# Right-hand rows for a graph-attention kernel: one 96-row one-hot product per edge group in place of three 128-row ones, with the gathered rows of all four groups added on TensorE

## The diff under test

The right-hand rows are now loaded for each group by itself: 32 nodes with three bf16 parts each, stacked on 96 partitions (partition 3n + k holds part k of node n), 512 bytes a partition. The one-hot columns compare the offset with a table that holds each node number three times, so that one product over 96 partitions picks and adds all three parts. A quad so takes four window loads with four base registers in place of one. The edges' offsets are loaded, and the sums stored, for two quads at a time. TensorE adds the gathered rows of all four groups by the identity, and the VectorE addition is gone; the relu of groups 2 and 3 reads PSUM. A new semaphore releases the first relu after two groups. SyncE's loop over the quads is written out in full, and the scratch for dynamic DMA is set to 8192. The first stage makes a table of 704 bases in place of 176.

```diff
-LAST_BASE = (PAD - P) // SPAN
+STACK = 3 * SPAN
...
-    m.base = sb("xr_base", [1, QUADS], I32)
+    m.base = sb("xr_base", [1, SUBS], I32)
+    m.third = sb("third", [P, 1])
...
+    m.numbered = [ctx.enter_context(nc.semaphore(f"att_numbered{h}")) for h in range(2)]
...
-    m.xr = sb("e_xr", [P, 4, ROW3], BF16)
+    m.xr = sb("e_xr", [P, 4, G, DIM], BF16)
     m.used = [0, 0]
+
+
+def window_bases(nc, m, sp, k):
+
+    return nc.values_load_multi_w_load_instructions(m.base[0:1, k * G:k * G + G], engines=[sp.engine], min_val=0, max_val=PASSES - 1,
+                                                    skip_runtime_bounds_check_because="the table is clipped to this range where it is made")[1]
+
+
+def load_numbers(sp, m, k):
+
+    h = k // 2 % 2
+    numbers = m.d_rel[k * G:(k + 2) * G, :].rearrange("g e -> (g e)")
+    sp.dma_start(m.drow[0:STACK, 2 * h:2 * h + 2, :].rearrange("p q e -> p (q e)"), numbers.partition_broadcast(STACK)).then_inc(m.numbered[h], 16)
+
+
+def load_window(nc, sp, m, k):
+
+    parts = m.d_xr.rearrange("n (k c) -> (n k) c", k=3)
+    bases = window_bases(nc, m, sp, k)
+    for g in range(G):
+        sp.dma_start(m.xr[0:STACK, k % 4, g, :], parts[bass.ds(bases[g] * STACK, STACK), :]).then_inc(m.loaded[k % 4], 16)
...
-                dve.tensor_scalar(m.base[:, :], ps_base, float(LAST_BASE), None, ALU.min).then_inc(s["base"], 1)
+                dve.tensor_scalar(m.base[:, 0:half], ps_base[0], float(PASSES - 1), None, ALU.min).then_inc(s["base"], 1)
+                dve.tensor_scalar(m.base[:, half:SUBS], ps_base[1], float(PASSES - 1), None, ALU.min).then_inc(s["base"], 1)
+                dve.tensor_copy(m.third[0:STACK, :], ps_third)
...
-                dve.tensor_scalar(rel16[:, :, :], rel[:, :, :], -1.0, float(P), ALU.max, ALU.min).then_inc(s["tables"], 1)
+                dve.tensor_scalar(rel16[:, :, :], rel[:, :, :], -1.0, float(SPAN), ALU.max, ALU.min).then_inc(s["tables"], 1)
...
-            def load(q):
-                r = q.slot % 4
-                if q.since(4):
-
-                    sp.wait_ge(s["sel"], q.k - 3)
-                    sp.wait_ge(s["edges"], q.k - 3)
+            def load(k):
+                if k % 2 == 0:
+                    sp.wait_ge(s["sel"], k - 2)
+                    sp.wait_ge(s["edges"], k - 3)
                     settle(sp, m)
-                base = sp.value_load(m.base[0:1, bass.ds(q.k, 1)], min_val=0, max_val=LAST_BASE)
-                sp.dma_start(drow[:, r, :], m.d_rel[bass.ds(q.k * G, G), :].rearrange("g e -> (g e)").partition_broadcast(P)).then_inc(loaded[r], 16)
-                sp.dma_start(xr[:, r, :], m.d_xr[bass.ds(base * SPAN, P), :]).then_inc(loaded[r], 16)
-
-            def load_rows(q):
-                p = q.slot // RUN
-                if q.since(2 * RUN):
-
-                    sp.wait_ge(s["tops"], q.run - 1)
+                    load_numbers(sp, m, k)
+                else:
+                    sp.wait_ge(s["edges"], k - 3)
                     settle(sp, m)
-                subs = bass.ds(q.run * SUBS_RUN, SUBS_RUN)
-                sp.dma_start(rows[:, p, :], m.d_rows[subs, :].unsqueeze(0).to_broadcast([HEADS, SUBS_RUN, ROWS])).then_inc(s["rows"][p], 16)
-
-            def store(q):
-                r = q.slot % 4
-                sp.wait_ge(s["acc"], q.k + 1)
+                load_window(nc, sp, m, k)
+
+            def load_rows(run):
+                if run >= 2:
+                    sp.wait_ge(s["tops"], run - 1)
+                    settle(sp, m)
+                subs = m.d_rows[run * SUBS_RUN:(run + 1) * SUBS_RUN, :]
+                sp.dma_start(rows[:, run % 2, :], subs.unsqueeze(0).to_broadcast([HEADS, SUBS_RUN, ROWS])).then_inc(s["rows"][run % 2], 16)
+
+            def store(k):
+                h = k // 2 % 2
+                sp.wait_ge(s["acc"], k + 2)
                 settle(sp, m)
-                sp.dma_start(m.d_hist[bass.ds(q.k * P, P), :], flat(acc[:, r, :, :])).then_inc(stored[r], 16)
+                sp.dma_start(m.d_hist[k * P:(k + 2) * P, :].rearrange("(q p) c -> p q c", p=P),
+                             acc[:, 2 * h:2 * h + 2, :, :].rearrange("p q h c -> p q (h c)")).then_inc(stored[h], 16)
 
...
-            def quad(q):
-                if q.exists():
-                    if q.since(4):
-                        load(q)
-                    if q.at == 0:
-                        load_rows(q)
-                if not q.known() and q.at == 4:
-                    blank_slots(q)
-                if q.known() and QUADS - RING <= q.k < QUADS - RING + FOURS:
-                    reload(q.k - (QUADS - RING))
-                if q.since(STORE_LAG):
-                    store(q.ago(STORE_LAG))
-            over_quads(sp, quad, behind=STORE_LAG)
+            for k in range(QUADS + STORE_LAG):
+                if k < QUADS:
+                    if k >= 4:
+                        load(k)
+                    if k % RUN == 0:
+                        load_rows(k // RUN)
+                if RING <= k < QUADS - RING and k % RUN == 4:
+                    blank_slots(k // RUN - 2)
+                if QUADS - RING <= k < QUADS - RING + FOURS:
+                    reload(k - (QUADS - RING))
+                if k % 2 == 1 and k > STORE_LAG:
+                    store(k - STORE_LAG - 1)
             sp.wait_ge(m.prepared, 16 * BLANKS)
-            for r in range(4):
-                sp.wait_ge(stored[r], 16 * (QUADS // 4))
+            for h in range(2):
+                sp.wait_ge(stored[h], 16 * (QUADS // 4))
...
-                dve.wait_ge(loaded[r], (q.of(4) + 1) * 32)
+                dve.wait_ge(numbered[r // 2], (q.of(4) + 1) * 16)
                 if q.since(2):
                     dve.wait_ge(s["edges"], q.k - 1)
-                dve.tensor_scalar(sel[:, b, :], drow[:, r, :], m.lane[:, 0:1], None, ALU.is_equal).then_inc(s["sel"], 1)
-
-            def sum_edges(q):
+                dve.tensor_scalar(sel[0:STACK, b, :], drow[0:STACK, r, :], m.third[0:STACK, 0:1], None, ALU.is_equal).then_inc(s["sel"], 1)
+
+            def relus(q):
+
                 b = q.slot % 2
-                dve.wait_ge(s["edges"], q.k + 1)
-                dve.wait_ge(gathered[q.slot], (q.turn + 1) * 64)
                 if q.since(2):
                     dve.wait_ge(s["score"], q.k - 1)
-                dve.tensor_tensor(edge[:, b, 2:4, :], ps_edge[b][1][:, :].rearrange("p (g c) -> p g c", g=2),
-                                  xl[:, q.slot * G + 2:q.slot * G + 4, 0:DIM], ALU.add).then_inc(s["summed"], 1)
-
-            def relus(q):
-
-                b = q.slot % 2
+                dve.wait_ge(s["half"], q.k + 1)
                 dve.scalar_tensor_tensor(out=edge[:, b, 0:2, :], in0=ps_edge[b][0][:, :].rearrange("p (g c) -> p g c", g=2), scalar=0.0,
                                          in1=m.att_relu[:, :].unsqueeze(1).to_broadcast([P, 2, DIM]),
                                          op0=ALU.max, op1=ALU.mult).then_inc(s["relu"], 1)
-                dve.wait_ge(s["summed"], q.k + 1)
-                dve.scalar_tensor_tensor(out=edge[:, b, 2:4, :], in0=edge[:, b, 2:4, :], scalar=0.0,
-                                         in1=att_relu.unsqueeze(1).to_broadcast([P, 2, DIM]),
+                dve.wait_ge(s["edges"], q.k + 1)
+                dve.scalar_tensor_tensor(out=edge[:, b, 2:4, :], in0=ps_edge[b][1][:, :].rearrange("p (g c) -> p g c", g=2), scalar=0.0,
+                                         in1=m.att_relu[:, :].unsqueeze(1).to_broadcast([P, 2, DIM]),
                                          op0=ALU.max, op1=ALU.mult).then_inc(s["relu"], 1)
...
-                    dve.wait_ge(stored[r], q.of(4) * 16)
+                    dve.wait_ge(stored[r // 2], q.of(4) * 16)
...
-                if live:
-                    sum_edges(q)
...
             def edges(q):
                 r, b = q.slot % 4, q.slot % 2
-                pe.wait_ge(loaded[r], (q.of(4) + 1) * 32)
+                pe.wait_ge(loaded[r], (q.of(4) + 1) * 16 * G)
                 pe.wait_ge(s["sel"], q.k + 1)
                 if q.since(2):
-                    pe.wait_ge(s["summed"], q.k - 1)
                     pe.wait_ge(s["relu"], 2 * q.k - 3)
-                for g in (2, 3, 0, 1):
+                for g in range(G):
+                    if g == 2 and q.since(2):
+                        pe.wait_ge(s["relu"], 2 * q.k - 2)
                     out = ps_edge[b][g // 2][:, g % 2 * DIM:g % 2 * DIM + DIM]
-                    for part in range(3):
-                        last = pe.matmul(out, sel[:, b, g * P:g * P + P], xr[:, r, part * DIM:part * DIM + DIM],
-                                         start=(part == 0), stop=(part == 2 and g >= 2))
-                    if g < 2:
-                        if g == 0:
-                            pe.wait_ge(gathered[q.slot], (q.turn + 1) * 64)
-                        last = pe.matmul(out, m.ident[:, :], xl[:, q.slot * G + g, 0:DIM], start=False, stop=True)
```

(62 more changed lines are left out.)

8 lines of the change are left out of this document (2 added, 6 removed).

## The program it belongs to

```python
xl = (x @ W_l).reshape(N, HEADS, HEAD_DIM)
xr = (x @ W_r).reshape(N, HEADS, HEAD_DIM)
e = xl[src] + xr[dst]
e = jnp.where(e >= 0, e, NEG_SLOPE * e)
score = jnp.einsum('ehd,hd->eh', e, att)
m = jax.ops.segment_max(score, dst, num_segments=N)
m = jnp.where(jnp.isfinite(m), m, 0.0)
ex = jnp.exp(score - m[dst])
denom = jax.ops.segment_sum(ex, dst, num_segments=N)
alpha = ex / (denom[dst] + SM_EPS)
agg = jax.ops.segment_sum(alpha[:, :, None] * xl[src], dst, num_segments=N)
```

## The kernel as it stood

| what | value |
|---|---|
| time, median of 3 runs | 1404.67 us (1397.93 to 1417.42) |
| the profiled execution, its own time | 1402.6 us |
| its span in the profile | 1400.9 us |
| mean granted TensorE clock of the span | 0.916 |
| PE busy | 1128.2 us, 81% |
| VectorE (DVE) busy | 1082.7 us, 77% |
| ScalarE (ACT) busy | 836.8 us, 60% |
| GpSimd (POOL) busy | 816.0 us, 58% |

### Its profile

The page is one execution under the profiler, slowest core; times in us unless marked ns, Lnnn a source line. Parts: engine busy times, 40 slices in busy tenths (PEclk is TensorE's granted clock), DMA queues, the critical chain, the costliest instruction groups (busy, mean ns, idle before and its releaser), DMA issues. The chain is left out here.

```text
span 1400.9 us, 24939 instructions
## 1 busy us (share of the span) xinstructions
PE 1128.2 (81%) x5659; PEld 840.4 (60%) x5659; DVE 1082.7 (77%) x2307; ACT 836.8 (60%) x3252; POOL 816.0 (58%) x849
## 2 busy tenths in 40 slices
PE   6969788788887897788877778788977464899994
PEld 4438567666666675666756667666755363465652
DVE  7758998898988998879978898888995794034345
ACT  3421587787876887768966688767885232232330
POOL 6427476767766776667766766667770735013133
PEclk9979998999999999999999999999999775899997
DMA  7556587777877776777866776669741253344420
GB/s 201 157 170 181 147 201 196 202 192 206 210 184 205 206 204 185 186 195 200 205 173 184 206 196 188 190 178 276 206 103 46 69 185 136 100 142 135 135 81 16
DMA packets 167497, 237.47 MB, mean 170 GB/s; under 512 B 40112, under 2 KB 134017, under 8 KB 167406
## 3 DMA queue, kind: packets, MB, share of 16 engines
q1 hardware_dynamic: 123310, 130.22, 33.0%
q0 software_dynamic: 41216, 103.67, 28.6%
q10 hardware_dynamic: 2880, 2.66, 0.6%
HBM read 189.57 MB, written 48.91 MB: 170 GB/s over the span
## 5 line engine op out<-in xcount | busy, mean ns | idle before, releaser
L1084 POOL DMA_INDIRECT gathered_rows<-d_xl,e_idx x576 | 546.9, 950 | 251.0 <-issue 150.1
L1513 ACT ACTIVATE e_prod<-gathered_rows,e_prod 128x64 f32<-128x64 f32 x2728 | 670.3, 334 | 5.7
L1458 PE MATMUL bank<-e_prod,e_selt 128*128 128x260 f32 x1408 | 363.4, 403 | 33.2 <-ACT e_prod L1513 26.8
L1409 PE MATMUL bank<-gathered_rows,ident 128*128 128x256 f32 x704 | 233.8, 416 | 126.7 <-DMA gathered_rows<-d_xl,e_idx 123.2
L1458 PEld LDWEIGHTS bank<-e_prod,e_selt 128*128 128x128 f32 x1408 | 276.8, 202 | 90.8 <-ACT e_prod L1513 23.7
L1404 PE MATMUL bank<-e_xr,e_sel 128*128 128x256 bf16 x2112 | 297.9, 279 | 8.2 <-DVE e_sel L1150 8.2
L1404 PEld LDWEIGHTS bank<-e_xr,e_sel 128*128 128x128 bf16 x2112 | 208.7, 100 | 78.2 <-issue 15.1
L1175 DVE TENSOR_REDUCE e_score<-e_edge 128x16 f32<-128x1024 f32 x176 | 212.5, 1208 | 0.3
L1409 PEld LDWEIGHTS bank<-gathered_rows,ident 128*128 128x128 f32 x704 | 113.7, 203 | 148.3 <-DMA gathered_rows<-d_xl,e_idx 139.4
L1158 DVE TENSOR_TENSOR e_edge<-bank,gathered_rows 128x512 f32<-128x512 f32 x176 | 119.3, 678 | 72.5 <-PE bank L1409 72.0
L1084 POOL DMA_INDIRECT gathered_rows<-d_xl,src_cols x112 | 106.3, 949 | 61.0 <-issue 31.1
(11 more groups left out here) (315 smaller groups left out, 1061.6 us busy)
## 6 DMA issues: line engine op xcount, KB each, us to landing
e_xr<-d_xr SPq DMA_DIRECT2D x176, 192.0 KB
d_hist<-e_acc SPq DMA_DIRECT2D x176, 130.0 KB
e_drow<-d_rel SPq DMA_DIRECT2D x176, 128.0 KB
w_rows<-in_L_ffn_w_dram SPq DMA_DIRECT2D x16, 1024.0 KB, 7.4
gathered_rows<-d_xl,e_idx POOLq DMA_INDIRECT x576, 4.8
d_in<-lambda_w SPq DMA_DIRECT2D x18, 350.7 KB
e_rows<-d_rows SPq DMA_DIRECT2D x22, 192.5 KB
x_rows<-in_x_dram SPq DMA_DIRECT2D x8, 512.0 KB, 4.8
```

The lines of the kernel that those rows point to most:

```text
L1084: pool.indirect_dma_start(xl[:, q.slot * G + g, :], None, m.d_xl, bass.IndirectOffsetOnAxis(ap=column, axis=0)).then_inc(gathered[q.slot], 16)
L1409: last = pe.matmul(out, m.ident[:, :], xl[:, q.slot * G + g, 0:DIM], start=False, stop=True)
L1458: last = pe.matmul(ps_agg[b], selt[:, b, g, :], flat(prod[:, b, g, :, :]), start=(g == 0), stop=(g == G - 1))
L1513: last = act.activation(prod[:, b, g, h, 0:HEAD], xl[:, q.slot * G + g, h * HEAD:h * HEAD + HEAD], ACT.Copy, scale=prod[:, b, g, h, HEAD:H ...
```

## A guess before measuring

The prediction took GpSimd's gather issue, at least 5.0 us a quad, as the limit after VectorE's relief; 0.25 us over 176 quads gave 44 us, so 1404.7 - 44 = 1361 us, 8 times in 10 between 1328 and 1405 us.

## Measured

The kernel now needs 0.85% more time.

| what | before | after |
|---|---|---|
| time, median | 1406.67 us (42 runs, 1391.84 to 1423.34) | 1415.32 us (42 runs, 1405.78 to 1437.42) |
| ratio after / before | | 1.0085, 95% interval 1.0065 to 1.0105 |
| span of the profiled execution | 1400.9 us | 1420.2 us |
| VectorE busy in the span | 1082.7 us | 985.6 us |
| TensorE busy in the span | 1128.2 us | 1141.2 us |

The kernel became slower by 0.85%, a small difference that lies outside the measurement's uncertainty. It was forecast at 1361 us, with 1328 to 1405 us as the range. The two profiled executions lie 19.3 us apart, more than twice the 8.65 us between the medians, so what their rows differ by overstates the loss.

A forecast was written before the change was run, and what follows sets the result against it.

The forecast's parts named there:

- GpSimd's 5.0 us a quad as the floor: Edge stage: GpSimd issues a gather each 1.25 us, so a quad falls from 5.45 us to no less than 5.0.
- and so on VectorE: Edge stage: GpSimd's waits for ring places hang on each run's maxima and so on VectorE, relieved of 0.68 us a quad.
- a bit over half of 79 us: Edge stage, 176 quads: of at most 79 us, 44 us gained, at 5.2 us a quad, since run-end waits stay.
- TensorE even: Edge stage: TensorE's edges of a quad stay nearly even, 2.2 us before and 2.16 us after.
- grow from 1.2 to 2.2 us: Edge stage, TensorE: the work left after a late gather grows from about 1.2 to 2.2 us.
- the first relu starts early: Edge stage: the first relu starts after half of the work left behind a late gather.
- 384 packets of 512 bytes for 128 of 1536: Edge-stage loads: DMA loses some bytes of offsets and gains packets, held to be about even.
- The way to a slower kernel that the prediction named: Edge stage: four small window loads a quad delay gathers, TensorE loses 0.1 us a quad net, about 1422 us; no separate chance.
- TensorE's order being tied to the first group's gather: Edge stage, part of the slower case: TensorE waits on late gathers with its order tied to the first group; about 1422 us.

## Afterwards

### Why the prediction was wrong

**Main cause.** The edge stage is paced by GpSimd, which issues a gather each 1.25 us, 40.1 us for the 32 of a run, and then stands still for a ring place at the end of every run, 3.5 us in the kernel before, mean of 16 runs. That place comes free at the end of a loop: a late gather lands, TensorE does the edges of that quad, weighted sums and the next quad's edges, with two small products for the maxima queued behind them, VectorE works through its list from the one product to the subtraction of the maxima (3.2 us), ScalarE weighs. VectorE's addition of the gathered rows is not on this loop; at 13 of 14 run ends from 300 to 900 us VectorE was done with it and waited again, for TensorE's small product, so taking it away gave nothing. Leaving that addition out of the kernel before, so that the relu reads PSUM, left the time at 1409.3 us beside 1403.7 us: VectorE's busy time fell from 522.8 to 457.1 us in 600 us, and its waits for TensorE rose from 74.4 to 131.6 us. Moving the two small products up in TensorE's order, in the changed kernel, took GpSimd's wait for ScalarE from 84.3 to 38.0 us and the time from 1415.3 to 1360.6 us; the kernel before, timed beside it, took 1403.7 us.

**The step that failed.** The prediction rightly named GpSimd's 5.0 us a quad as the floor and saw that GpSimd waits for ring places which hang on the run's maxima. It then said "and so on VectorE", because VectorE was the fullest engine, 88 of 100 us. That step was argued from busy shares and not from what the maxima wait for. The timeline of the kernel before showed it: VectorE waited 5.20 us for the edges, added for 0.69 us, and then stood idle for another 2.11 us until TensorE had turned the carried maxima; only its 3.2 us of work behind that lie on the loop. From that step followed the forecast that a bit over half of 79 us would be gained, 44 us, a share for which no row was given; the measured gain was none, and the ratio is 1.0085.

**TensorE even.** The count was 2.2 us of edges a quad before and 2.16 us after, and that is close: TensorE's busy time from 300 to 900 us was 489.8 us before, 486.0 us after. But on the loop the part behind the landing counts. The prediction saw it grow from 1.2 to 2.2 us (2.05 us by its own terms, as the first group's one-hot product runs ahead of the wait) and then set it aside, since the first relu starts early. The relu is not what the loop waits for. In the changed kernel one quad took 3.35 us from the landing to the sums, at a clock that fell while it was at work: behind a wait of 4.32 us its first pair of float32 products took 0.70 us at a granted clock of 0.91, the last two 1.06 us each at 0.50, and the next quad's 0.60 us at 1.00. The added work costs: with TensorE adding the rows of all four groups, VectorE none, and the loads as before, the kernel measured 1.0062 times the time before (1.0031 to 1.0094); with the new window loads and products alone, 1.0018 (0.9969 to 1.0066). So the loss of 0.85% comes mostly with the additions on TensorE.

**Loads.** That 384 packets of 512 bytes for 128 of 1536 would be about even held as far as the runs tell: with the windows alone, loads and shorter products together made no difference that can be measured, and the DMA share fell from 0.74 to 0.72, in the whole change to 0.71, over 600 us. The way to a slower kernel that the prediction named, gathers delayed by small loads, does not show as a steady delay: where TensorE waited for the late quad's rows they came 7.2 us after their last issue before, 7.6 us with the windows alone and 6.6 us in the changed kernel. It had also named TensorE's order being tied to the first group's gather. The 1.0062 holds that tie and the added products together and does not tell them apart.

**Where the gain went.** It was hidden, not absent. With the two small products moved up in both kernels, the kernel before takes 1381.1 us (10 runs) and the changed one 1360.6 us (4 runs), timed side by side. The 20 us between them are what the change brings once the loop is shorter. How they split is open: with the windows and the moves the kernel took 1377.0 us, and depending on whether times or ratios to the kernel before are compared, the end of VectorE's addition accounts for 16 or 11 of the 20 us. No run shows where in a run's time it saves them.

**What stays open.** The 15.5 us that 21 runs lost in the changed kernel's profile agree with its links, which came to 19.5 us a run for 18.7 us, 0.8 us more; the timed medians differ by only 8.65 us. In the profile of the kernel with TensorE's additions alone 21 runs took 906.8 us, before 904.1, and its links add up to 18.7 us as before: the part from TensorE's first use of the late quad's rows to the subtraction grew from 8.4 to 10.4 us while those rows were taken up 2.0 us sooner after their issue. One profile of each is too little to place 9 us. Why gathers land late at the run ends was not tried: from the end of the last issue to TensorE's first use 6.9 us pass there in the kernel before, mean of 18 runs, while the median from issue to landing is 4.7 us. The Trainium skill, page "DMA: Bandwidth & Descriptors", section "Anatomy of one DMA — SWDGE (gpsimd) path", fits 2.0 us plus the bytes over 436,000 to one DMA on this path; for 128 rows of 260 float32 values, 1040 bytes, that is an estimate of 2.3 us. This case's gathers take longer, 4.7 us before and 4.1 us after, while other gathers and loads are in flight, and the measured figures decide.

### What to carry to other kernels

When an engine that issues at a fixed pace stands still once a round, follow that one wait back link by link before taking work off the fullest engine; work that is not a link of it buys only more waiting. Small products on which such a loop hangs belong ahead of bulk work in the order of an in-order engine: two moves of this kind brought 55 us here, while the 119 us of VectorE's additions, left out alone, brought nothing. When an instruction is left out, the idle time ahead of it moves to the line behind it, so compare the sum of an engine's waits and not one line. And a change that brings nothing may be worth timing again once the loop is shorter.

### What the runs showed of the hardware

TensorE with less to do was granted a lower clock. From 300 to 900 us the kernel with the windows alone had TensorE busy for 438 us, waiting 123 us for gathers, at 0.87 of the clock; the kernel with the additions on TensorE alone had it busy for 560 us, waiting 39.7 us, at 0.99. In the kernel before, a pair of float32 products right after a wait of 6.91 us took 1.22 us, at a granted clock of 0.50, and the same kind of pair 6.4 us later 0.60 us, at 1.00: the levels of 1.2 and 2.4 GHz. The Trainium skill, page "TensorE: Matmul & The Clock Gate", section "Part 1: The HAM clock gate", says that the clock has just these two levels and follows how busy the array has been; the trace agrees. With the windows alone the float32 products of the weighted sums took 444 ns on average, 400 ns before, so work taken off TensorE is partly paid back in slower products.
